# Moving the load of TensorE's weight offsets to another step of the expert loop

**Profiler page.** The page is one execution under the profiler, slowest core; times in us unless marked ns, Lnnn a source line. Parts: engine busy times, 40 slices in busy tenths (PEclk is TensorE's granted clock), DMA queues, the critical chain, the costliest instruction groups (busy, mean ns, idle before and its releaser), DMA issues.

```text
span 396.2 us, 8741 instructions
## 1 busy us (share of the span) xinstructions
PE 330.3 (83%) x3095; PEld 226.3 (57%) x3096; DVE 244.7 (62%) x637; ACT 159.6 (40%) x305; POOL 162.5 (41%) x266
## 2 busy tenths in 40 slices
PE   8679699789988899789798979779999999999300
PEld 7255445346555456446576635458888888878200
DVE  3356677886888777887332237965555555555377
ACT  2353424344554436446677351134333443334000
POOL 5374532253444324214344414125555555555400
PEclk9999959996999869999999898999999999999855
DMA  5484659725161021061004551124454445453294
GB/s 195 111 209 137 169 173 321 216 83 184 55 215 41 16 93 43 3 214 41 16 29 134 165 209 53 55 68 132 156 155 152 150 158 159 141 165 110 83 355 165
DMA packets 44575, 52.77 MB, mean 133 GB/s; under 512 B 4736, under 2 KB 40736, under 8 KB 44544
## 3 DMA queue, kind: packets, MB, share of 16 engines
q1 hardware_dynamic: 35248, 33.72, 27.4%
q0 software_dynamic: 5328, 14.56, 11.2%
q10 hardware_dynamic: 3968, 4.07, 3.2%
HBM read 28.08 MB, written 17.83 MB: 116 GB/s over the span
## 4 chain that ended last, share of the span: by engine, by line
PE 64%; DVE 19%; ACT 5%; issue 4%; POOL 3%; DMA 3%; ACTq 1%; SPq 0%; POOLq 0%; DVEq 0%
PE ps L921 14%; PE ps L759 8%; PE ps L932 7%; PE ps L715 6%; PE ps L740 6%; DVE row_max L1100 5%; DVE x_sb L1325 4%; PE ps L899 3%; PE ps L812 3%; PE ps L688 2%; PE ps L779 2%; PE ps L661 2%; PE ps L926 2%; DVE pos_onehot L1284 2%; PE ps L718 2%
## 5 line engine op out<-in xcount | busy, mean ns | idle before, releaser
L1100 DVE TENSOR_REDUCE row_max<-ps 128x1 f32<-128x512 f32 (+3 forms) x152 | 93.2, 655 | 18.8 <-PE ps L718 14.1
L653 POOL DMA_INDIRECT pair_dram<-ys_sb,row_i x63 | 60.2, 956 | 52.6 <-DVE ys_sb L1310 41.5
L715 PE MATMUL ps<-k_stack,q_stack 96*128 96x512 bf16 (+3 forms) x192 | 58.3, 357 | 11.5 <-DVE row_max L1100 10.3
L921 PE MATMUL ps<-w_sb,xs_feat 128*128 x252 | 66.2, 385 | 1.2 <-ACT xs_feat L1058 0.5
L740 PE MATMUL ps<-q_stack,k_stack 98*128 98x128 bf16 x576 | 52.1, 231 | 4.7 <-DMA q_stack<-neg_max 2.8
L921 PEld LDWEIGHTS ps<-w_sb,xs_feat 128*128 128x128 f32 x252 | 46.5, 190 | 12.3 <-issue 6.7
L740 PEld LDWEIGHTS ps<-q_stack,k_stack 98*128 98x128 bf16 x576 | 38.8, 104 | 17.6 <-issue 11.5
L1052 ACT ACTIVATE silu_sb<-ps 128x128 f32<-128x128 f32 x63 | 17.5, 278 | 63.3 <-PE ps L921 63.3
L1293 DVE COPY act_feat<-ps 128x128 f32<-128x128 f32 x63 | 18.4, 292 | 37.8 <-PE ps L926 37.7
L629 POOL DMA_INDIRECT xs_dram<-h_tok,slot_i x32 | 32.2, 1007 | 16.3 <-DVE slot_i L1183 10.9
L932 PE MATMUL ps<-w_sb,act_feat 128*128 x126 | 37.7, 382 | 0.0
(11 more groups left out here) (161 smaller groups left out, 475.5 us busy)
## 6 DMA issues: line engine op xcount, KB each, us to landing
w_sb<-in_L_ffn_w SPq DMA_DIRECT2D x8, 1024.0 KB, 5.6
xs_tok<-xs_dram SPq DMA_DIRECT2D x63, 128.0 KB, 2.2
xs_dram<-zeros SPq DMA_DIRECT2D x1, 4096.0 KB, 15.4
gathered<-pair_dram SPq DMA_DIRECT2D x8, 512.0 KB, 7.4
w_sb<-in_L_ffn_w SPq DMA_DIRECT2D x1, 2048.0 KB, 9.3
w_sb<-in_L_ffn_w ACTq DMA_DIRECT2D x1, 2048.0 KB, 10.3
q_stack<-parts SPq DMA_DIRECT2D x12, 128.0 KB, 2.5
k_stack<-parts SPq DMA_DIRECT2D x12, 128.0 KB, 2.7
```

The costliest lines, as they stand in the source:

```text
L653: pool.indirect_dma_start(pair_dram, bass.IndirectOffsetOnAxis(row_i[:, b:b + 1], 0), ys_sb[:, b % RING, :], None).then_inc(ys_stored[b % ...
L715: last = pe.matmul(ps[:, a % 2, n * kw:(n + 1) * kw], query(slice(0, ROWS), i, h), k_stack[0:ROWS, h, k0:k0 + kw], start=True, stop=not di ...
L921: last = pe.matmul(ps[:, n % 2, 0:D], xs_feat[:, r, c, :], w1_sb[:, bass.ds(at + c * EXPERTS * D, D)], start=(c == 0), stop=(c == DC - 1))
L1100: dve.tensor_reduce(row_max[:, part, i, heads[0]:heads[-1] + 1], ps[:, a % 2, 0:len(heads) * kw].rearrange("p (h k) -> p h k", h=len(heads ...
```

**Starting point.**

- median of 3 runs: 397.0 us (396.19 to 403.16)
- profiled execution, its own time: 398.0 us
- its span: 396.2 us
- granted TensorE clock, mean of the span: 0.929
- busy, PE / PEld / DVE / ACT / POOL: 83% / 57% / 62% / 40% / 41%
- share of the chain that ended last, PE: 64%
- of it L921 / L932 / L899 / L926: 14% / 7% / 3% / 2%
- window 300 to 352 us (in the loop): PE busy, granted clock: 51.64 us of 52.00, 1.00
- the same window: DVE / ACT / POOL busy: 27.78 / 20.33 / 29.24 us

**Computes.**

```python
topk_w, topk_ids = lax.top_k(scores, K)              # K = 4 of E = 32
...
sort_idx = jnp.argsort(ids)                          # tokens sorted by expert
xs = jnp.take(flat, tok_idx, axis=0)
group_sizes = jnp.bincount(ids, length=E).astype(jnp.int32)
gu = lax.ragged_dot(xs, w1, group_sizes)             # first layer, 256 -> 2 x 128
g, u = jnp.split(gu, 2, axis=-1)
act = jax.nn.silu(g) * u
ys = lax.ragged_dot(act, w2, group_sizes)            # second layer, 128 -> 256
...
routed = jnp.sum(y.reshape(T, K, H) * topk_w[..., None].astype(ys.dtype), axis=1)
```

**Patch.** The load moves from the start of a step with r = 3 to a step with r = 2, the last step of a turn, behind its first-layer matmuls and ahead of its transposes. It loads the offsets of blocks b-2 to b+5: the second-layer matmuls of the same step use the first of them, and the first-layer matmuls of the step use the registers of the load before. The tile w_off grows by four entries, so that the last load stays inside it. The number of loads and their size stay as they were.

```diff
@@ -320,7 +320,7 @@
         below, below_rows = small("below", [P, EXPERTS], F32), small("below_rows", [P, EXPERTS], F32)
         rows_less = small("rows_less", [P, EXPERTS], F32)
         block_cols = small("block_cols", [P, 4], F32)
-        w_off = small("w_off", [1, OFF_PAD + MAX_BLOCKS + RING], I32)
+        w_off = small("w_off", [1, OFF_PAD + MAX_BLOCKS + 2 * RING], I32)
         x_row = small("x_row", [1, 1 + MAX_BLOCKS + 2 * RING], I32)
         place = small("place", [P, 2 * TILES * TOPK], I32)
         place_f = small("place_f", [P, 2 * TILES * TOPK], F32)
@@ -905,29 +905,29 @@
 
             def group(b):
 
-                pe.load(offsets, w_off[0:1, bass.ds(b - RING + OFF_PAD, 2 * RING)])
-
-            def offset(back):
-                return pe.snap(offsets[RING + back], min_val=0, max_val=(EXPERTS - 1) * D)
+                pe.load(offsets, w_off[0:1, bass.ds(b - 2 + OFF_PAD, 2 * RING)])
+
+            def offset(n):
+                return pe.snap(offsets[n], min_val=0, max_val=(EXPERTS - 1) * D)
 
             def step(b, n, r, q):
-                g = (r - (RING - 1)) % RING
-                if g == 0:
-                    group(b)
+                since = (r + 2) % RING
                 if n < MAX_BLOCKS:
-                    at = offset(g)
+                    at = offset((since or RING) + 2)
                     pe.wait_ge(xs_ready, b + 1)
                     for c in range(DC):
                         last = pe.matmul(ps[:, n % 2, 0:D], xs_feat[:, r, c, :], w1_sb[:, bass.ds(at + c * EXPERTS * D, D)],
                                          start=(c == 0), stop=(c == DC - 1))
                     last.then_inc(gate_up, 1)
+                if since == 0:
+                    group(b)
                 if 1 <= n <= MAX_BLOCKS:
                     pe.wait_ge(act_ready, b)
                     pe.transpose(ps[:, 4 + (n - 1) % 2, 0:P], act_sb[:, (r - 1) % RING, :], ident[:, :]).then_inc(act_turned, 1)
                 if n + 2 < MAX_BLOCKS:
                     turn_x(b + 2, n + 2, (r + 2) % RING, q + int(r >= RING - 2))
                 if n >= 2:
-                    at = offset(g - 2)
+                    at = offset(since)
                     pe.wait_ge(act_feat_ready, b - 1)
                     pe.matmul(ps[:, 6 + n % 2, 0:D], act_feat[:, (r - 2) % RING, :], w2_sb[:, bass.ds(at, D)],
                               start=True, stop=True).then_inc(down, 1)
@@ -936,7 +936,7 @@
 
             turn_x(0, 0, 0, 0)
             turn_x(1, 1, 1, 0)
-            group(-1)
+            group(-2)
             over_blocks(pe, step)
```

**Forecast.** The prediction took TensorE's matmuls to bound the expert blocks. 13 turns x 0.32 = 4.2 us plus about 0.3 us outside the loop gave 397.0 - 4.5 = 392.5 us, range 391.0 to 396.0 us.

**Outcome.** Run time went up by 4.2%.

The changed kernel took 413.2 us, median of 4 runs (410.88 to 414.64), against 396.6 us before: the ratio is 1.042, with a 95% interval of 1.037 to 1.048. It is slower by about 16.6 us. The profiled execution took 414.6 us, its span is 412.9 us. In the changed kernel L919 is the line of the first-layer matmuls (L921 before); L926, L899, L932, L908 and L444 are what they were.

The account below looks back on a forecast made before the run.

Parts of the forecast that it names:

- the bad case: In the loop, the load stands bare before the transposes; a turn loses some 0.6 us instead of 0.32, kernel about 401 us.
- What bounds the kernel here: In the expert blocks, TensorE's matmuls alone form the chain; 0.32 us of a 6.80 us turn is no ordinary matmul time.
- Nothing is removed by the change: the same load runs as often.: At the turn's start, the load of eight offsets, 0.62 us, only moves out of line with the branch.
- What the new place can hide: Behind four first-layer matmuls, 0.5 to 0.7 us of standing takes the 0.62 us load; queued matmuls cover some 0.8 us.
- The strongest way to the other side: Behind the first-layer matmuls the queue holds too little; transposes of 0.11 us cannot rebuild a lead; a turn loses some 0.6 us.
- The gain that was forecast: In the loop, 13 turns x 0.32 = 4.2 us, and about 0.3 us for the loads outside it.

**Why the prediction was wrong.**

The prediction was 392.5 us, in a range of 391.0 to 396.0 us, with 401 us as the bad case. The kernel took 413.2 us. The main cause of the measured outcome is the start address of the register load: it moved from a multiple of 16 bytes to 4 bytes past one, and the load went from 0.62 to 2.63 us in each turn of the loop. With the padding ahead of the table cut from five entries to four, and nothing else changed in the new order of instructions, the load took 1.05 us, the idle time between the blocks disappeared and the ratio to the kernel before was 0.993 (0.985 to 1.001) instead of 1.042.

- **What bounds the kernel here.** The prediction read from the chain of waits that TensorE's matmuls are the limit and that 0.32 us of each 6.80 us turn is time in which the array has run dry. Right: with the load aligned in its new place a turn took 6.50 us, and the chain there consists of matmuls alone.
- **"Nothing is removed by the change: the same load runs as often."** This is the step that failed. The sum carried the old duration, 0.62 us, over to the new load. It is the same in count and size, but not in address. The diff showed this: the first loaded entry went from b - 4 + 5 with b = 3, 7, 11 to b - 2 + 5 with b = 2, 6, 10, that is from entries 4, 8, 12 to 5, 9, 13. An index can name the right block and still lie at another place in a 16-byte piece. The old padding of five, which made those entries multiples of four, was a clue. In the old place and with the order of instructions untouched, one more entry of padding made the load 2.19 us and the kernel 423.2 us, in a single execution.
- **What the new place can hide.** I estimated that a delay up to some 0.8 us would be covered by queued matmuls, beside 0.5 to 0.7 us in which the sequencer stands waiting for the activations. The standing was longer than that: in the kernel before, in the last step of a turn, the sequencer shows no instruction of its own from 298.15 to 299.29, which is 1.14 us with the handing out of matmuls in it, and the activations that it waits for are written at 299.24. The trace of the changed kernel shows nine matmuls queued at the start of the load, which lasted from 297.0 to 298.87, some 1.9 us. So the cover was no smaller than I thought; 2.6 us went past it by 0.7 us, and with the refilling of an empty queue a turn lost 1.23 us against the aligned version (7.73 - 6.50).
- **The strongest way to the other side.** The prediction named a queue that holds too little behind the first-layer matmuls, with 0.6 us lost in a turn. The symptom was that one, idle array ahead of the transposes, but its reason was not: the queue held plenty, and the load was four times as long.
- **The gain that was forecast.** The prediction had 4.2 us in the loop. With the start aligned the 13 turns took 84.50 us against 88.37 us before, so 3.87 us, in one execution of each. The timed ratio of 0.993 has an interval that just includes 1, as the earlier stages vary by as much from one execution to the next (block 0 began at 258.70 us before and at 261.62 us after). So the size is seen in the trace and not proved by the times.

How the pieces sum: of the 16.7 us between the two spans, 12.1 us lie in the loop and 2.1 us in the blocks before and behind it (1.32 + 0.79). The first load, ahead of block 0, took 2.12 us instead of 0.79 us and yet cost nothing in the end: TensorE's next transpose of activations waited for VectorE in both kernels (2.08 us before, 1.50 us after). The 2.33 us by which that transpose starts later and the 0.15 us behind the blocks lie where nothing was changed.

The Trainium skill gives a floor of about 600 ns for a `tensor_load` (DMA: Bandwidth & Descriptors, the section "Latency and other measured facts"). The traces agree with it for TensorE's eight registers from a start on 16 bytes (588 to 635 ns in the 13 turns of the kernel before), and disagree for SyncE, whose loads of four row numbers took 298 ns there. The Trainium skill (Runtime: NRT & Kernel Launch, the section "Instruction fetch mechanics") puts register loads from HBM at about 200 ns per register even in bulk. No run here shows such a load from HBM. For SBUF, with the loads where the kernel before has them, the runs show a price of that kind, 0.27 to 0.31 us per register, only when the start is off 16 bytes; from a start on 16 bytes it is about 0.075 us per register.

What stays open: why the load in the loop is 0.43 us longer in its new place, with either start (1.05 instead of 0.62 us on 16 bytes, 2.63 instead of 2.19 us off them). More matmuls started during the load there, nine where four started during a load off 16 bytes in the old place. But their number alone does not explain it, nor does the order of instructions: the load of the last written-out step ahead of the loop has the same place behind the first-layer matmuls, ten matmuls started during it in the changed kernel, and it took 2.18 us, and 0.60 us with the start on 16 bytes. Whether 16 bytes and single reads are what the sequencer does, or only what its times look like, the runs don't tell either.

**What to carry to other kernels.**

When a load of registers is moved or its window shifted, work out the byte at which it starts in every turn, and pad the table so that this stays a multiple of 16; here one entry of padding was worth 15.9 us in the 13 turns of the loop alone (100.43 against 84.50 us). A duration from the old trace belongs to an instruction with its addresses, so before it is carried into a sum, compare each operand of the old and the new instruction, not only its size and count. An idle array with "issue" ahead of it points at the sequencer: look there at the rows of its own instructions, whose time counts in no busy column.

**What the runs showed of the hardware.**

- A load of registers from SBUF is 2.5 to 4.2 times as long when it starts 4 or 8 bytes past a multiple of 16 bytes: 2.19 us instead of 0.62 us for eight registers on TensorE in the old place, 2.63 us instead of 1.05 us in the new one, 1.26 us instead of 0.30 us for four on SyncE. Four and eight bytes off cost the same (2.189 and 2.193 us). Starts at 16, 32 and 48 past a multiple of 64 bytes cost no more than those on 64 (0.59 to 0.64 us in the turns of the kernel before).
- While its sequencer stands in such a load, TensorE goes on with what is queued: nine matmuls with their weight loads started during a load of 2.6 us.
- The loop's taken branch cost the array nothing here when no load stood behind it: with the aligned load in its new place the branch still took 0.21 us on the sequencer, and the chain has no gap there.
